# Two attention layers on eight cores: GpSimd's low parts behind VectorE's, roundings moved, full-height energy matmuls

### What is the reference?

```python
q = _conv1x1(x, Wq, bq).reshape(b, -1, hw)      # 64 channels, hw = 4096
k = _conv1x1(x, Wk, bk).reshape(b, -1, hw)
v = _conv1x1(x, Wv, bv).reshape(b, -1, hw)
energy = jnp.einsum('bcn,bcm->bnm', q, k)
att = jax.nn.softmax(energy.reshape(b, hw * hw), axis=-1).reshape(b, hw, hw)
out = jnp.einsum('bcm,bmn->bcn', v, att).reshape(b, -1, h, w)
out = _conv1x1(out, Wo, bo)
return gamma[0] * out + x                       # then the second layer, softmax over rows
```

### What does the change do?

Roundings of the blocks before the last 19: seven of eight go to ScalarE and the eighth to VectorE; GpSimd has none. GpSimd's low part of a block also waits for VectorE's low part of the block before. VectorE moves two blocks one after the other at each even block, and takes the chunk's negated maximum at the odd block. The queries lie in the same order in every tile (high part in partitions 0 to 63, low part in 64 to 127), and the second product of the energies uses all 128 rows, where it used 64 for each of two tiles.

```diff
 def hi_on(i):
     if i < LAST:
-        return ON_POOL if i % 2 else ON_ACT
+        return ON_DVE if i % 8 == 7 else ON_ACT
     return (ON_ACT, ON_POOL, ON_DVE)[(i - LAST) % 3]
...
                 for j in range(2):
                     t = 2 * u + j
-                    mm(dst[:, j, :], qs[:, t * P:(t + 1) * P], ks[:, cols(n)], start=True, stop=False)
-                for j in range(2):
-                    t = 2 * u + j
-                    rows = slice(j * D0, (j + 1) * D0)
-                    last = mm(dst[:, j, :], qs[rows, t * P:(t + 1) * P], k0lo[rows, cols(n)],
-                              start=False, stop=True)
+                    for k0 in (ks, k0lo):
+                        last = mm(dst[:, j, :], qs[:, t * P:(t + 1) * P], k0[:, cols(n)],
+                                  start=k0 is ks, stop=k0 is k0lo)
                 last.then_inc(s0_energy, 1)
...
-                    q = ps[0:D0, qk_bank(n), :].rearrange("p (t o q) -> p t o q", o=2, q=P)
-                    for odd in range(2):
-                        nc.scalar.activation(tiles_of(n, odd)(qs[odd * D0:(odd + 1) * D0, :]), q[:, :, odd, :],
-                                             ACT.Identity, bias=pc[0:D0, BQK0:BQK0 + 1])
+                    nc.scalar.activation(qs[0:D0, cols(n)], ps[0:D0, qk_bank(n), :], ACT.Identity,
+                                         bias=pc[0:D0, BQK0:BQK0 + 1])
...
                 if lo_on_pool(i):
+
+                    pool.wait_ge(*lo_done(i - 1))
                     pool.wait_ge(*hi_done(i))
...
-                low(tiles(qs[D0:P, cols(n)], 0), tiles(ps[0:D0, bank, :], 0), pc[0:D0, BQK0:BQK0 + 1],
-                    tiles(qs[0:D0, cols(n)], 0))
-                low(tiles(qs[0:D0, cols(n)], 1), tiles(ps[0:D0, bank, :], 1), pc[D0:P, BQK0S:BQK0S + 1],
-                    tiles(qs[D0:P, cols(n)], 1))
+                low(qs[D0:P, cols(n)], ps[0:D0, bank, :], pc[0:D0, BQK0:BQK0 + 1], qs[0:D0, cols(n)])
...
             for i in range(BLOCKS):
-                if i + AHEAD < BLOCKS:
-                    evacuate0(i + AHEAD)
+                if i % 2 == 0:
+
+                    for ahead in (i + AHEAD, i + 1 + AHEAD):
+                        if ahead < BLOCKS:
+                            evacuate0(ahead)
...
-                if i + AHEAD < BLOCKS and (i + AHEAD) % U0 == U0 - 1:
-                    negate_max((i + AHEAD) // U0)
+                last = i - 1 + AHEAD
+                if i % 2 and last < BLOCKS and last % U0 == U0 - 1:
+                    negate_max(last // U0)
```

More of the change, by code:

```diff
@@ L813, in input0 @@
                 nc.scalar.copy(xhi[:, n % XBUF, :, :], xs[:, n, :, :]).then_inc(p0_xhi, 1)
-            def tiles_of(n, odd):
-                return lambda a: a[:, cols(n)].rearrange("p (t o q) -> p t o q", o=2, q=P)[:, :, odd, :]
             def copy_turned(n):
@@ L1101, in low0 @@
                 dve.wait_ge(p0_hi, n + 1)
-                def tiles(a, odd):
-                    return a.rearrange("p (t o q) -> p t o q", o=2, q=P)[:, :, odd, :]
                 bank = qk_bank(n)
-                low(tiles(qs[D0:P, cols(n)], 0), tiles(ps[0:D0, bank, :], 0), pc[0:D0, BQK0:BQK0 + 1],
-                    tiles(qs[0:D0, cols(n)], 0))
-                low(tiles(qs[0:D0, cols(n)], 1), tiles(ps[0:D0, bank, :], 1), pc[D0:P, BQK0S:BQK0S + 1],
-                    tiles(qs[D0:P, cols(n)], 1))
+                low(qs[D0:P, cols(n)], ps[0:D0, bank, :], pc[0:D0, BQK0:BQK0 + 1], qs[0:D0, cols(n)])
                 for half in (0, D0):
@@ L1182, in round0 @@
                 dve.wait_ge(s0_exp, i + 1)
-                dve.wait_ge(s0_av, i - SLOTS + 1)
+                if i >= SLOTS:
+                    dve.wait_ge(s0_av, i - SLOTS + 1)
                 nc.vector.tensor_copy(phi[:, i % SLOTS, :], ring(i)).then_inc(hi_dve, 1)
             for i in range(BLOCKS):
-                if i + AHEAD < BLOCKS:
-                    evacuate0(i + AHEAD)
+                if i % 2 == 0:
+                    for ahead in (i + AHEAD, i + 1 + AHEAD):
+                        if ahead < BLOCKS:
+                            evacuate0(ahead)
                 if i == 2:
```

### What does the profiler show before the change?

One profiled execution on the slowest core, in us unless ns is written; L12 is line 12 of the kernel. 1 busy time (PEld: TensorE's weight loads), 2 busy tenths in 40 slices (PEclk: granted clock), 3 DMA queues, 4 the chain that ended last, 5 costly groups with the idle time before them and its releaser, 6 DMA issues.

```text
span 675.0 us, 7062 instructions; the slowest of 8 cores (664.4 to 675.0 us)
## 1 busy us (share of the span) xinstructions
PE 615.4 (91%) x2510; PEld 428.7 (64%) x2510; DVE 542.5 (80%) x626; ACT 473.7 (70%) x663; POOL 334.4 (50%) x162
## 2 busy tenths in 40 slices
PE   4998999999999999997888894999899999999997
PEld 2664655555555555554446783777678777887885
DVE  3897899999999999999749985799867667666334
ACT  4985678686877777778737543778667877886553
POOL 0852799999999999994204553466500000000000
PEclk9997799999999999999889896899899999999999
DMA  8100000000000000005100000000010001001000
GB/s 231 69 2 1 0 1 0 1 0 0 1 0 1 0 1 0 1 0 194 56 0 1 1 0 1 0 1 0 1 31 15 17 2 48 0 1 47 1 0 33
DMA packets 5363, 12.85 MB, mean 19 GB/s; under 512 B 1232, under 2 KB 1488, under 8 KB 5328
## 3 DMA queue, kind: packets, MB, share of 16 engines
q1 hardware_dynamic: 5328, 12.40, 6.2%
HBM read 10.29 MB, written 2.11 MB: 18 GB/s over the span
## 4 chain that ended last, share of the span: by engine, by line
DVE 45%; PE 43%; issue 8%; ACT 2%; DMA 1%; DVEq 0%; SPq 0%; ACTq 0%
PE ps L718 20%; DVE plo L1197 13%; DVE ring_values L1129 7%; DVE xs L1129 6%; DVE plo L1324 5%; DVE unit_neg L1234 3%; DVE prob L1129 3%; PE ps L712 3%; PE ps L544 3%; PE ps L618 3%; PE ps L472 3%; PE ps L521 2%; PE ps L564 2%; PE ps L525 2%; PE ps L671 2%
## 5 line engine op out<-in xcount | busy, mean ns | idle before, releaser
L544 PE MATMUL ps<-phi,v_low 128*128 128x512 f32 x256 | 117.5, 459 | 15.5 <-DVE plo L1197 15.1
L1324 DVE TENSOR_TENSOR plo<-prob,phi 128x1024 fp32r<-128x1024 f32 x64 | 99.3, 1553 | 38.0 <-ACT prob L981 38.0
L544 PE MATMUL ps<-plo,v_low 128*128 128x512 f32 x256 | 101.3, 396 | 0.0
L1234 DVE TENSOR_REDUCE unit_neg<-ps 128x1 f32<-128x1024 f32 x48 | 58.6, 1221 | 43.0 <-PE ps L618 43.0
L974 ACT ACTIVATE phi<-ps 128x1024 fp32r<-128x1024 f32 x64 | 65.5, 1023 | 38.2 <-PE ps L712 38.2
L521 PE MATMUL ps<-ks,qs 128*128 128x512 f32 x256 | 85.0, 414 | 1.7 <-DVE v_low L1096 1.5
L544 PEld LDWEIGHTS ps<-phi,v_low 128*128 128x128 f32 x256 | 48.7, 190 | 55.3 <-DVE plo L1197 34.0
L940 ACT ACTIVATE ps<-ps,unit_neg 128x1024 f32<-128x1024 f32 x48 | 52.2, 1088 | 36.0 <-DVE unit_neg L1234 36.0
L718 PE MATMUL ps<-phi,v_low 128*128 128x512 f32 x256 | 71.4, 403 | 1.4 <-ACT phi L974 1.4
L718 PE MATMUL ps<-phi,v_high 128*128 128x512 f32 x256 | 71.0, 403 | 0.0
L525 PE MATMUL ps<-v_low,qs 64*128 64x512 f32 x256 | 65.4, 507 | 0.0
(11 more groups left out here) (146 smaller groups left out, 1256.9 us busy)
## 6 DMA issues: line engine op xcount, KB each, us to landing
xs<-x_in SPq DMA_DIRECT2D x16, 512.0 KB, 5.7
y_out<-xs SPq DMA_DIRECT2D x8, 256.0 KB, 2.0
att<-z_dram SPq DMA_DIRECT2D x4, 256.0 KB, 4.3
att<-w_parts SPq DMA_DIRECT2D x1, 384.0 KB, 12.6
att<-w_parts SPq DMA_DIRECT2D x1, 256.0 KB, 7.0
wo0s<-w_o SPq DMA_DIRECT2D x1, 128.0 KB, 12.2
ident<-identity SPq DMA_DIRECT2D x1, 64.0 KB, 8.2
z_dram<-rzg SPq DMA_DIRECT2D x4, 2.0 KB, 1.4
```

Source lines behind the costliest of these rows:

```text
L544: last = mm(ps[:, n % 2, :], v0[:, 2 * u + j, :], part[:, i % SLOTS, j * BANK:(j + 1) * BANK], start=u == 0 and j == 0 and part is phi, st ...
L1234: nc.vector.tensor_reduce(unit_neg[:, g // GROUP % 2, i, w:w + 1], ps[:, bank:bank + 2, :].rearrange("p k n -> p (k n)"), AX.X, ALU.max, n ...
L1324: nc.vector.tensor_tensor(plo[:, u % SLOTS, :], prob[:, u % SLOTS, :], phi[:, u % SLOTS, :].bitcast(F32), ALU.subtract).then_inc(s1_lo, 1)
```

### What were the times without the change?

| | before |
|---|---|
| time, median of 3 runs | 675.4 us (673.58 to 675.49) |
| the profiled execution: time, span of its slowest core | 676.81 us, 675.0 us |
| spans of the eight cores | 664.4 to 675.0 us |
| mean granted TensorE clock of the cores | 0.958 to 0.981 |
| PE (TensorE) busy | 615.4 us, 91% |
| DVE (VectorE) busy | 542.5 us, 80% |
| ACT (ScalarE) busy | 473.7 us, 70% |
| POOL (GpSimd) busy | 334.4 us, 50% |

### Did it help?

New time over old: 0.957, so faster.

The changed kernel takes 646.05 us as the median of 4 runs (645.77 to 646.48), the kernel before 675.44 us in the same comparison (673.58 to 675.99). The ratio is 0.957 with a 95% interval of 0.9551 to 0.9589: 29 us faster, more than twice what was forecast.

The account below looks back on a forecast made before the run. VectorE was taken to bound the main loop before the change and ScalarE after it: a pair of blocks falls from 4.33 to about 4.1 us, 12 us over 54 pairs, 13 with the start, giving 663 us, between 655 and 671.

Parts of the forecast that it names:

- ScalarE as the new bound: First layer's main loop: with seven roundings in eight blocks instead of four, ScalarE becomes the bound, about 4.1 us for two blocks.
- The pair of blocks, 4.33 to 4.1 us: First layer's main loop: two blocks fall from 4.33 to about 4.1 us, 12 us over the 54 pairs before the last 19 blocks.
- The start, "perhaps 1 us": First stretch of the kernel: a few small instructions saved on ScalarE and VectorE, perhaps 1 us.
- The tail "stays": Tail of layer one: stays as it is, no gain.
- TensorE's lighter work: Energies on TensorE: full-height matmuls avoid the gap at each switch to half-height ones, some 1.84 us a block instead of 2.0.
- The scenario for slower: Main loop: ScalarE without slack, waits no longer overlap, a pair takes 4.4 us or more, about 680 us; chance of slower 0.09.
- The second layer: Layer two: stays as it is, no gain.

### Why was the prediction right in its direction and wrong in its size?

**The main cause.** The forecast took VectorE as the bound and GpSimd as what slows it. The traces show a stricter thing: in the kernel before, GpSimd's low part (2.39 us), VectorE's low part (done 1.09 us after the other's end) and GpSimd's rounding (done 0.91 us after that) ran one after another, 4.39 us for two blocks, and the loop took 4.40 us. The new division of work, in which GpSimd rounds no more, broke that row. With this division of work and the old half-height energies two blocks took 4.06 us and the kernel 656.25 us; with the new energies in the old division they stayed at 4.39 us and the kernel took 670.49 us. So the division of work is the main cause, some 19 of the 29 us by itself. That within it the rounding taken from GpSimd does this is read from the row above; it was not tried alone.

**ScalarE as the new bound: right.** It is busy for 50.00 of 50 us. With the eighth rounding given to it as well, two blocks took 4.23 us and the kernel 659.23 us.

**The pair of blocks, 4.33 to 4.1 us: the step that failed most.** Both ends were mis-sized. The forecast had 4.33 us from counting matmuls in a single stretch of 50 us (16 of 184 make 4.35); over 84 blocks the loop took 4.40 us. The 4.1 us priced a rounding on ScalarE at 1.0 us. Its length is 1.05 us, but the next instruction starts before it ends. The timeline of ScalarE in the changed kernel:

```profile
151.78 1.06 ACT L863 CAST phi<-xs 128x1024 fp32r<-128x1024 f32 x1
...
152.72 1.17 ACT L855 ACTIVATE xs<-xs,neg_max 128x1024 f32<-128x1024 f32 x1
...
153.86 1.16 ACT L855 ACTIVATE xs<-xs,neg_max 128x1024 f32<-128x1024 f32 x1
...
154.99 1.06 ACT L863 CAST phi<-xs 128x1024 fp32r<-128x1024 f32 x1
```

A rounding occupies ScalarE for 152.72 - 151.78 = 0.94 us and an exponential for 1.13 to 1.14 us. Then 2 x 1.14 + 1.75 x 0.94 + 0.06 = 3.98 us, and 4.01 us was measured. Over 54 pairs the gain is 54 x 0.39 = 21 us, where the forecast had 12. The exponential had been priced from start to start, the rounding near its length.

**The start, "perhaps 1 us": wrong.** The slowest core reached the exponential of block 10 at 76.5 instead of 84.2 us, 7.7 us earlier. 2.3 us of it lie before the first exponential. The other 5.4 us (25.4 to 20.0 us) go with TensorE's clock, in the windows of the slowest core before:

```profile
60.00:70.00 10.00, 10.00 (x31) 5.82 (x30) 7.23 (x12) 6.95 (x12) 2.00 (x2) 0.50 0.01 2
70.00:80.00 10.00, 10.00 (x31) 5.84 (x31) 8.27 (x12) 5.34 (x10) 7.78 (x4) 0.69 0.00 0
```

The granted clock was 0.50 there (1.2 of 2.4 GHz), and TensorE, busy without a gap, did 31 matmuls in 10 us. Three of the eight cores before were at 0.84 to 0.86 over 60 to 110 us and were the three slowest; after, all eight had 1.00. Three of the other five cores needed 19.9 to 20.0 us for the same ten blocks already before the change, so these 5.4 us of the slowest core are the clock's. The forecast had no term for it. On the time of the whole kernel it is worth some 3 us: in 14 of 19 executions of the kernel before, at least one core had a mean clock of 0.961 or less (the three cores of the trace have 0.958), and they took 674.7 to 675.9 us; the five others took 671.5 to 672.8 us.

A stretch of 10 us or more at 0.50 is in two traces, both of kernels with half-height energies: the kernel before, and the changed kernel with those energies put back (two cores). With full-height energies alone in the kernel before no core had it. Two cores were at a steady 0.81 from 50 us on, and went from block 0 to block 10 in 20.3 us all the same. That is a pattern over few traces; the runs do not show what in the change keeps the clock up.

**The tail "stays": wrong by 3 us.** Block 104 to block 118 took 29.2 us and then 24.8, of which five blocks of the loop explain 1 us. Before, ScalarE stood still for 3.10 us at the last chunk's maximum, after for 0.61 us:

```profile
310.99 1.15 ACT L864 ACTIVATE xs<-xs,neg_max 128x1024 f32<-128x1024 f32 x1 [3.10 <-DVE neg_max L1139]
```

```profile
280.06 1.15 ACT L855 ACTIVATE xs<-xs,neg_max 128x1024 f32<-128x1024 f32 x1 [0.61 <-DVE neg_max L1125]
```

The first line is the kernel before, the second the changed one. With full-height energies alone that stretch still took about 29 us, with half-height ones in the changed kernel 25, so it came with the new division too. Which part of it did this was not isolated.

**TensorE's lighter work: right in size, and its place was missed.** A block costs it 0.93 us of energies and 0.93 us of attention in the changed kernel (180.68 to 181.61 and 179.75 to 180.68 us), 1.86 us against the 1.84 forecast, and 2.00 with half-height ones. The half-height pair itself is not slower (0.42 us); the four matmuls behind it are, 1.12 instead of 0.93 us. The 39.1 us of idle time of the weight loads, from which the forecast took a gap at each switch, are 0.38 us a block; TensorE itself gained 0.14. The Trainium skill, TensorEngine Tiling (Array Packing), section "Key Properties", says that a change of tiling mode drains TensorE; the 0.19 us fit that. By itself this brings 4.7 us, none of it in the 84 blocks. On top of the division of work it brings 10 us (656.25 to 646.05 us), and only in part because TensorE had become the bound at 2.0 us a block: the 84 blocks fall from 170.6 to 168.2 us, 2.4 us. Most of the rest lies before block 20, where the six cores of the half-height variant with no stretch at 0.50 are some 2.5 us later than the changed kernel's and the two others some 10 us. Its fastest execution, in which no core had a mean clock under 0.970, took 652.58 us. The two parts alone bring 18.9 and 4.7 us, together 29.4.

**The scenario for slower did not come.** The forecast feared that ScalarE's waits for the chunks' maxima would no longer overlap with others. They were 2.2 us at each chunk of the loop before, and none is left in it after. That ScalarE, as the bound, no longer runs ahead of VectorE would explain it; this is argued, not tested. GpSimd's wait, feared as a cost, is neither cost nor gain in the loop: without it the kernel took 648.71 us (0.9556 to 0.968 of before) at the same 4.01 us for two blocks.

**The second layer: right.** Its loop took 247.6 us in both.

### What carries over to other kernels?

Where VectorE and GpSimd both read SBUF, look at when their instructions end: if each ends about its own length after the other's end, add them up as one resource, and take work away from it before ordering it better: here a wait that ordered the two changed nothing in the loop. Price an engine that may become the bound by the distance from start to start of its instructions, and its loop over many rounds, not by lengths and one window. When one part of a change moves the bound, price the other parts again at the new bound; here the lighter matmuls were worth nothing in the 84 blocks before and 2.4 us after. Then look core by core at the granted clock, before a gain in the time of the slowest core is credited to the loop.

### What did the runs show of the hardware that was not expected?

A wait for the path shared by VectorE and GpSimd falls on whichever starts second, and shows as a longer instruction, not as idle time: VectorE's low part took 1.22 us alone and 2.15 us, once 3.14 us, behind GpSimd; GpSimd's took 2.40 us alone and 3.26 us behind VectorE. VectorE's rounding of a block shows the same: 0.69 us alone, and in the changed kernel 0.88 us where GpSimd's low part ended 0.32 us after the rounding had begun.

A core of the old division with full-height energies ran at a granted clock of 0.81 from 110 to 185 us, and TensorE was busy for nearly all of that time (24.72, 25.00 and 24.70 of 25 us). Yet two blocks took this core 4.39 us from block 20 to block 104, and the cores at 1.00 took 4.40 us:

```profile
135.00:160.00 25.00, 25.00 (x95) 20.12 (x95) 25.00 (x29) 19.86 (x32) 25.00 (x12) 0.81 0.00 0
```

VectorE and GpSimd are busy for all 25 us there too, which fits their row as what sets the pace.
